# Middle attentions of a decoder kernel: position bias, maximum, reciprocal and value copies change engines

## The chip, the cores and the metric

The kernel runs on one core of a Trainium2 chip, in one launch. The metric is the device time in microseconds of one execution. Three runs of the kernel before took 1795.67, 1800.83 and 1802.89 us; the median is 1800.83 us.

## What is computed

A decoder of two layers on x (64 sequences of 64 positions, 128 channels) and a context of the same shape. Layer 0: attention, cross attention, causal attention with a mixture of 8 experts (2 per token). Layer 1: a quantised attention with a position bias, then cross attention, then causal attention with 4 experts (1 per token). The change lies in the quantised attention of layer 1 alone. For every sequence and each of 16 heads (of 8 channels) it is, in short:

```
q, k, v = fake_quant(rope(x Wq)), fake_quant(rope(x Wk)), fake_quant(x Wv)   # 8 bits, one scale per tensor
s   = q k^T / sqrt(8) + bias[h, i, j]     # causal: masked places get -1e30
p   = softmax(s)                          # over the keys j
p   = round(255 p) / 255                  # quantised with a fixed scale
y   = fake_quant(p v) Wproj
```

The scales of q, k and v need the minimum and maximum over all 4096 rows, so the stage begins only when every row is projected; the same holds for y behind it.

## The kernel before

The five engines run separate instruction streams, joined by semaphores, one set for each of four lanes. Rows are tiled by 128 (two sequences), 32 tiles, as 8 groups of 4 lanes; lane t owns the PSUM banks 2t and 2t+1 (`lo`, `hi`) and its own SBUF buffers. The phases follow each other: PH_A (layer 0's attentions and routing), PH_M0 (experts), PH_Q (projections of the quantised attention), PH_B (the middle attentions, which this change touches), PH_C (the last two attentions), PH_M1 (experts).

Within a phase every stage of a tile has a time for each engine that works on it, in the table `TIMES`, and a phase has a `BEAT`. `timetable` puts the four lanes one beat apart, wraps the times by four beats and sorts: so each engine's written order is fixed, and a stage whose time passes four beats runs one or two groups later (`late`). The numbers of the table set an order and nothing else: no engine waits for a time, each waits for semaphores, in its order. After a prologue the order is a loop over the groups.

One tile of PH_B goes like this. ACT: `quantise` (L943, three activations of 128 x 128 with scale and magic constant). DVE: `quantise` (L1629, three clamps). ACT: `centre` (L949, three). POOL: `own` (L661, keys masked per head, 128 x 512). PE: `values` (L999, brings the values to the layout of the heads, through PSUM). ACT: `values` (L955, copies them out). PE: `scores` (L1050, two sides of four matmuls; side 1 waits for side 0). Then for each half n of the heads (128 x 512 in one bank): DVE L1322 (times scale, plus bias, to SBUF), DVE L1325 (maximum), POOL L770 (subtracts the maximum), ACT L871 (exponential), DVE L1637 and L1639 (sum, reciprocal), DVE L1641 (times 255 and the reciprocal), ACT L877 (adds the magic constant, which rounds), PE L1073 (four transposes), ACT L881 (copies them out). PE L1083 weighs the values with both halves and DVE L1646 writes the result.

Ahead of PH_B stand the reduction over the partitions (POOL L759) and a chain of small DVE instructions for the scales, counted on `stat_dve`; the last of them is `sS` (L1620), the scale of the scores. ACT starts PH_B when the count reaches STAT_Y - 3. Phases A and C have the two PE pieces that the change brings to PH_B in another form: `causal_bf` is added in PSUM ahead of the scores (L1039, two bf16 matmuls with the identity), and the maximum is subtracted by a matmul with minus the identity (L1061).

## Time and profile before

| | |
|---|---|
| median of three runs | 1800.83 us (1795.67 to 1802.89) |
| profiled execution | 1804.59 us, span 1802.8 us |
| busy: PE, DVE, ACT, POOL | 1503.4, 1125.0, 892.4, 1028.8 us |
| granted clock of PE, mean | 0.83 |
| PH_B, from the first quantisation to the last result | 923.5 to 1175.0 us |

A line of the order of time gives start, duration, engine, source line, operation, operands with shapes, how many instructions are merged, and in brackets the idle time ahead of it with the one that ended it. Matmuls are pipelined: the distance of two starts says more than a duration.
### The profile page before, as it was taken

The page shows a single profiled execution, that of the slowest core. Times are in us where ns is not written, and L with a number is a line of the kernel's source. Part 1 is how long each engine was busy: PE and PEld are TensorE (multiplying, and loading weights), DVE is VectorE, ACT ScalarE, POOL GpSimd, SP SyncE. Part 2 cuts the span into 40 slices and gives each one's busy share as a digit, 9 for nine tenths or more (in the row PEclk, how much of TensorE's full clock was granted, in tenths as well). Part 3 has the DMA queues.
Part 4 walks back from the last instruction along what each step waited for, and adds up shares of the span by engine and source line. Part 5 has one row for each costly group of instructions (what it writes and reads, how often), then busy time and mean ns, then how long its engine had stood idle before and what let it go on. Part 6 is the DMA issues. An engine that isn't in the chain of part 4 may idle for free.

```text
span 1802.8 us, 47732 instructions
## 1 busy us (share of the span) xinstructions
PE 1503.4 (83%) x16142; PEld 1087.7 (60%) x16142; DVE 1125.0 (62%) x3474; ACT 892.4 (49%) x2463; POOL 1028.8 (57%) x1979
## 2 busy tenths in 40 slices
...
DMA packets 78878, 55.14 MB, mean 31 GB/s; under 512 B 17505, under 2 KB 74465, under 8 KB 78241
## 3 DMA queue, kind: packets, MB, share of 16 engines
...
q10 hardware_dynamic: 2016, 0.35, 0.1%
...
## 4 chain that ended last, share of the span: by engine, by line
PE 53%; POOL 17%; DVE 13%; issue 10%; ACT 3%; DMA 2%; SPq 1%; DVEq 0%; POOLq 0%; ACTq 0%
PE bank L1050 12%; PE bank L1073 9%; PE bank L1083 8%; PE bank L1152 4%; PE bank L999 4%; POOL rstd L640 3%; POOL scratch_out L725 3%; PE bank L1061 3%; POOL h L646 2%; PE bank L1092 2%; PE bank L1161 2%; PE bank L1022 2%; PE bank L992 2%; PE bank L1211 1%; POOL scratch_rows L701 1%
## 5 line engine op out<-in xcount | busy, mean ns | idle before, releaser
L1327 DVE TENSOR_REDUCE rmax_bf<-bank 128x8 bf16<-128x512 f32 (+1 forms) x320 | 196.1, 630 | 215.6 <-PE bank L1050 215.6
L1073 PE MATMUL bank<-ident,big 128*128 128x128 f32 x1408 | 262.5, 325 | 23.7 <-ACT big L871 21.2
L637 POOL TENSOR_TENSOR veps<-mv,eps 128x1 f32<-128x1 f32 (+1 forms) x256 | 49.1, 192 | 389.2 <-DVE mv L1295 378.7
L1083 PEld LDWEIGHTS bank<-vb,big 128*64 128x64 f32 x5632 | 214.5, 161 | 48.1 <-issue 28.7
L881 ACT ACTIVATE big<-bank 128x512 f32<-128x512 f32 (+1 forms) x384 | 209.6, 563 | 54.0 <-PE bank L1073 49.9
L1083 PE MATMUL bank<-vb,big 128*64 128x18 f32 (+1 forms) x5632 | 231.7, 230 | 4.3 <-ACT big L881 4.2
L1050 PE MATMUL bank<-kown,qk 32*64 32x256 f32 (+1 forms) x2560 | 216.6, 410 | 18.2 <-ACT vb L861 2.7
L871 ACT ACTIVATE big<-bank 128x512 f32<-128x512 f32 (+1 forms) x320 | 173.1, 554 | 109.3 <-PE bank L1061 108.4
L1073 PEld LDWEIGHTS bank<-ident,big 128*128 128x128 f32 x1408 | 197.1, 168 | 49.1 <-ACT big L871 32.7
L640 POOL TENSOR_TENSOR rstd<-veps,minus_half 128x1 f32<-128x1 f32 (+1 forms) x256 | 159.5, 623 | 20.1
L1050 PEld LDWEIGHTS bank<-kown,qk 32*64 32x64 f32 x2560 | 71.8, 141 | 150.4 <-PE bank L1050 86.7
L992 PE MATMUL bank<-ident,h 128*128 128x128 f32 x224 | 73.1, 326 | 83.2 <-DVE h L1567 41.8
L770 POOL TENSOR_TENSOR big<-big,rmax 128x512 f32<-128x512 f32 x64 | 66.7, 1043 | 124.8 <-DVE rmax L1325 124.8
L1061 PE MATMUL bank<-rmax_bf,minus_bf 128*128 128x512 bf16 (+1 forms) x320 | 122.8, 394 | 12.3 <-DVE rmax_bf L1327 12.2
L630 POOL TENSOR_TENSOR unused_pool<-eps 128x1 f32<-128x1 f32 x396 | 79.0, 200 | 74.2 <-DVE row_idx L1429 27.3
L1152 PE MATMUL bank<-hT,qkv 128*128 128x128 f32 x864 | 119.2, 282 | 0.7 <-ACT hT L911 0.7
L701 POOL DMA_INDIRECT scratch_rows<-rows_to,row_idx x96 | 100.4, 1046 | 20.2 <-issue 20.1
L1152 PEld LDWEIGHTS bank<-hT,qkv 128*128 128x128 f32 x864 | 108.5, 197 | 1.0 <-issue 0.9
L646 POOL TENSOR_SCALAR h<-xres,mv,rstd 128x128 f32<-128x128 f32 x128 | 102.0, 797 | 0.0
L1050 PE MATMUL bank<-kown,qkvq 32*64 32x256 f32 x512 | 72.2, 654 | 30.5 <-ACT vb L955 25.6
L886 ACT ACTIVATE oT<-bank 128x128 f32<-128x128 f32 x64 | 17.7, 277 | 160.6 <-PE bank L1089 160.6
L992 PEld LDWEIGHTS bank<-ident,h 128*128 128x128 f32 x224 | 34.3, 153 | 97.6 <-issue 70.3
...
## 6 DMA issues: line engine op xcount, KB each, us to landing
...
```

Source lines behind the costliest of these rows:

```text
L640: nc.gpsimd.tensor_tensor(rstd[:, t, 0:n], veps[:, t, 0:n], minus_half[:, 0:n], ALU.pow)\
L646: nc.gpsimd.tensor_scalar(dst[:, t], src[:, t], mv[:, t, 0:1], rstd[:, t, c:c + 1], ALU.subtract, ALU.mult).then_inc(S["norm"][t], 1)
L701: pool.indirect_dma_start(m["rows"], bass.IndirectOffsetOnAxis(ap=row_idx[:, use, s_:s_ + 1], axis=0), rows_out0[:, use, s_] if phase == P ...
L871: nc.scalar.activation(P_(t)[:, mine], P_(t)[:, mine] if quantised else (lo if n == "0" else hi)(t)[:, 0:half], ACT.Exp, scale=1.0 if quan ...
L881: nc.scalar.activation(PT(t)[:, mine], (lo if n == "0" else hi)(t)[:, 0:half], ACT.Copy, bias=-MAGIC if quantised else 0.0).then_inc(S["pT ...
L992: nc.tensor.transpose(hi(t)[:, 0:P], src[:, t], ident[:, :]).then_inc(S["rows_ps"][t], 1)
L1050: last = nc.tensor.matmul(bank[2 * t + n][64 * b:64 * b + 64, cols], q[rows_, 64 * b:64 * b + 64], kown[rows_, t, 0:heads // 4, 64 * b:64 ...
L1061: nc.tensor.matmul(bank[2 * t + n][:, 0:hh * T], minus_bf[:, :], rmax_bf[:, t, n * hh:(n + 1) * hh].unsqueeze(2).broadcast_to([P, hh, T]), ...
L1073: last = nc.tensor.transpose(bank[2 * t + n][:, c * P:(c + 1) * P], P_(t)[:, j * P:(j + 1) * P], ident[:, :])
L1083: last = nc.tensor.matmul(lo(t)[64 * b:64 * b + 64, j * W:(j + 1) * W], PT(t)[:, j * P + 64 * b:j * P + 64 * b + 64], vb[:, b, j], start=T ...
L1152: last = nc.tensor.matmul(bank[2 * t + i // 4][:, i % 4 * P:(i % 4 + 1) * P], expert_w[:, t, i * P:(i + 1) * P], hT[:, t], start=True, sto ...
L1327: nc.vector.tensor_reduce(rmax_bf[:, t, n * hh:(n + 1) * hh], ps, AX.X, ALU.max)\
```

## The change

The bias, once ready, is divided by the scale of the scores, bounded at -1e30 and split into three bf16 pieces whose sum carries nearly the fp32 value (seven DVE instructions ahead of DVE's part of PH_B; PE waits for them with STAT_BIAS). The pieces lie in `bias_bf`, in the space of layer 0's expert weights. In `scores` PE first adds the three pieces to both banks (six matmuls of 128 x 512), then the scores on top. DVE takes the maximum straight from PSUM, PE subtracts it (L1061's line now serves PH_B too), and ACT's exponential reads PSUM and multiplies by `sS`. DVE makes sum and reciprocal, POOL multiplies by it, ACT multiplies by 255 and rounds. `centre` is one activation for all three tensors, and DVE copies the values out of PSUM instead of ACT. The table's times for PH_B and its beat (8.3 to 6.7) are new, which gives every engine another order; the weighing is up to two groups late on PE and DVE, every other stage at most one. `NEG` is -1e30.

```diff
     "ctx_T": {PH_A: seq(1), PH_C: seq(1)},
 
     "att_ps": {PH_A: seq(3, "k", "proj", "side", "scores", "low0", "low1", "pT0", "pT1", "o"), PH_Q: seq(1, "proj"),
-               PH_B: seq(1, "proj", "side", "scores", "pT0", "pT1", "o"),
+               PH_B: seq(1, "proj", "side", "scores", "low0", "low1", "pT0", "pT1", "o"),
                PH_C: seq(1, "k", "proj", "side", "scores", "low0", "low1", "pT0", "pT1", "o")
                + [(1, e) for e in ("proj", "side", "scores", "low0", "low1", "pT0", "pT1", "o")]},
 
...
 
     "rope": {PH_Q: seq(1, "cos", "sin", "done"), PH_C: seq(1, "cos", "sin", "done")},
     "conv": {PH_C: seq(3)},
-    "quant": {PH_B: [(i, e) for e in "abc" for i in range(3)], PH_C: seq(1, "a", "b", "c")},
-
-    "soft": {PH_B: seq(1, "biased0", "biased1", "sum0", "inv0", "normed0", "sum1", "inv1", "normed1")},
+    "quant": {PH_B: [(i, e) for e in "ab" for i in range(3)] + [(0, "c")], PH_C: seq(1, "a", "b", "c")},
+
+    "soft": {PH_B: seq(1, "sum0", "inv0", "sum1", "inv1")},
     "rounded": {PH_B: seq(1, "0", "1")},
 
     "logit_ps": {PH_A: seq(1), PH_C: seq(1)},
...
 
 TABLE = {PH_M0: 26, PH_M1: 26 + 2 + 22}
 COUNTED = {PH_M0: 2, PH_M1: 26 + 2 + 2}
-STAT_Y = 15
+STAT_QKV = 12
+STAT_BIAS = STAT_QKV + 7
+STAT_Y = STAT_BIAS + 3
 W0, D0 = C, C + 1
 X1, D1 = slice(C, 2 * C), 2 * C
 ROW0, ROW1 = C + 2, 2 * C + 1
...
         ("project", 0, dict(pe=12.500, act=14.500)), ("rope", 0, dict(dve=15.400, pool=16.500)),
         ("range", 0, dict(dve=20.000))],
     PH_B: [
-        ("quantise", 0, dict(act=17.492, dve=0.000)), ("shift0", 0, dict(dve=20.776, pool=53.541)),
-        ("values", 0, dict(pe=23.502, act=37.905)), ("scores", 0, dict(pe=25.655)),
-        ("shift1", 0, dict(dve=26.552, pool=57.023)), ("normalise0", 0, dict(dve=30.345, act=57.109)),
-        ("centre", 0, dict(act=31.604)), ("normalise1", 0, dict(dve=37.005, act=57.597)),
-        ("own", 0, dict(pool=40.479)), ("turn0", 0, dict(pe=43.833, act=62.187)),
-        ("weigh", 0, dict(pe=50.939, dve=46.495)), ("turn1", 0, dict(pe=47.558, act=64.328)),
-        ("softmax0", 0, dict(act=47.631)), ("softmax1", 0, dict(act=51.446))],
+        ("quantise", 0, dict(act=0.000, dve=12.582)), ("own", 0, dict(pool=2.965)), ("centre", 0, dict(act=7.744)),
+        ("values", 0, dict(pe=14.354, dve=20.804)), ("scores", 0, dict(pe=20.646)),
+        ("shift0", 0, dict(dve=26.413, pe=21.995)), ("normalise0", 0, dict(dve=29.982, pool=22.002, act=27.485)),
+        ("normalise1", 0, dict(dve=30.881, pool=22.728, act=29.113)), ("shift1", 0, dict(dve=27.299, pe=23.773)),
+        ("softmax0", 0, dict(act=24.908)), ("softmax1", 0, dict(act=26.203)),
+        ("turn0", 0, dict(pe=29.703, act=32.439)), ("turn1", 0, dict(pe=32.039, act=33.442)),
+        ("weigh", 0, dict(pe=34.264, dve=42.612))],
     PH_C: [
         ("quantise", 0, dict(dve=0.000)), ("y_rows", 0, dict(pe=11.008, act=7.547)),
         ("y_out", 0, dict(pe=13.870, dve=8.939)), ("stats", 0, dict(dve=9.246, pool=18.139)),
...
         ("tail", 0, dict(pool=4.000)), ("store", 0, dict(pool=15.000))],
 }
 ROUTING = ("collect", "choose", "ranks", "ranked", "places", "scatter")
-BEAT = {PH_A: 17.500, PH_M0: 1.600, PH_Q: 3.000, PH_B: 8.300, PH_C: 14.000, PH_M1: 2.900}
+BEAT = {PH_A: 17.500, PH_M0: 1.600, PH_Q: 3.000, PH_B: 6.700, PH_C: 14.000, PH_M1: 2.900}
 
 
 def timetable(phase, engine):
...
         qhigh = sb("qhigh", [P, 4])
         magic = sb("magic", [P, 1])
         sS = sb("sS", [P, 1])
+        per_sS = sb("per_sS", [P, 1])
 
         bank = [ctx.enter_context(nc.psum_tensor(f"bank{i}", [P, 512], F32)) for i in range(2 * G)]
+
+        bias_bf = w["f0_w1"][:, 0:24 * T].bitcast(BF16).rearrange("p (i h k) -> p i h k", i=3, k=T)
 
         def lo(t):
             return bank[2 * t]
...
 
             def own_b(at, t):
 
-                pool.wait_ge(S["quant"][t], at("quant", 1, "c"))
+                pool.wait_ge(S["quant"][t], at("quant", 0, "c"))
                 nc.gpsimd.tensor_tensor(*own_keys(t, 16, qkvq[:, t, 1]), ALU.mult).then_inc(S["kblk"][t], 1)
 
             def add(t, dst, in0, in1):
...
                 at = counter(PH_B, r)
                 if name == "own":
                     own_b(at, t)
-                if name in ("shift0", "shift1"):
+                if name in ("normalise0", "normalise1"):
                     n = int(name[-1])
-                    pool.wait_ge(S["shift"][t], at("shift", 0, f"max{n}"))
+                    pool.wait_ge(S["soft"][t], at("soft", 0, f"inv{n}"))
                     pv = P_(t)[:, n * 512:(n + 1) * 512].rearrange("p (h k) -> p h k", k=T)
-                    nc.gpsimd.tensor_tensor(pv, pv, rmax[:, t, 8 * n:8 * n + 8].unsqueeze(2).broadcast_to([P, 8, T]),
-                                            ALU.subtract)\
+                    nc.gpsimd.tensor_tensor(pv, pv, rinv[:, t, 8 * n:8 * n + 8].unsqueeze(2).broadcast_to([P, 8, T]),
+                                            ALU.mult)\
                         .then_inc(S["pool_x"][t], 1)
 
             run(pool, "pool", PH_B, stage_b)
...
                 n = name[-1]
                 mine = slice(half * (n == "1"), half * (n == "1") + half)
                 if name in ("softmax0", "softmax1"):
-                    if quantised:
-                        act.wait_ge(S["pool_x"][t], at("pool_x", 0, n))
-                    else:
-                        act.wait_ge(S["att_ps"][t], at("att_ps", use, "low" + n))
-                    nc.scalar.activation(P_(t)[:, mine], P_(t)[:, mine] if quantised else
-                                         (lo if n == "0" else hi)(t)[:, 0:half], ACT.Exp,
-                                         scale=1.0 if quantised else float(C // heads) ** -0.5)\
+                    act.wait_ge(S["att_ps"][t], at("att_ps", use, "low" + n))
+                    nc.scalar.activation(P_(t)[:, mine], (lo if n == "0" else hi)(t)[:, 0:half], ACT.Exp,
+                                         scale=sS[:, :] if quantised else float(C // heads) ** -0.5)\
                         .then_inc(S["probs"][t], 1)
                 if name in ("normalise0", "normalise1"):
-                    act.wait_ge(S["soft"][t], at("soft", 0, "normed" + n))
-                    nc.scalar.activation(P_(t)[:, mine], P_(t)[:, mine], ACT.Copy, bias=MAGIC)\
+                    act.wait_ge(S["pool_x"][t], at("pool_x", 0, n))
+                    nc.scalar.activation(P_(t)[:, mine], P_(t)[:, mine], ACT.Identity, scale=QMAX, bias=magic[:, :])\
                         .then_inc(S["rounded"][t], 1)
                 if name in ("turn0", "turn1"):
                     act.wait_ge(S["att_ps"][t], at("att_ps", use, "pT" + n))
...
                 if name == "centre":
 
                     act.wait_ge(S["quant"][t], at("quant", 2, "b"))
-                    for i in range(3):
-                        nc.scalar.activation(qkvq[:, t, i], qkvq[:, t, i], ACT.Copy, bias=-MAGIC)\
-                            .then_inc(S["quant"][t], 1)
-                if name == "values":
-                    act.wait_ge(S["att_ps"][t], at("att_ps", 0, "proj"))
-                    for odd in range(2):
-                        half = slice(64 * odd, 64 * odd + 64)
-                        ins = nc.scalar.activation(
-                            vblocks(t, 16)[half, :, :, 9 * odd:9 * odd + 8],
-                            hi(t)[half, 2 * P:3 * P].rearrange("p (b j d) -> p b j d", b=2, d=8), ACT.Copy)
-                    ins.then_inc(S["v"][t], 1)
+                    nc.scalar.activation(qkvq[:, t], qkvq[:, t], ACT.Copy, bias=-MAGIC).then_inc(S["quant"][t], 1)
                 attention_stage(PH_B, name, use, t, at, None)
 
             def stage_c(name, use, t, r):
...
             slots(PH_M0)
             run(act, "act", PH_Q, stage_q)
 
-            act.wait_ge(stat_dve, STAT_Y - 3)
+            act.wait_ge(stat_dve, STAT_QKV)
             run(act, "act", PH_B, stage_b)
             act.wait_ge(w_layer1, 16 * len(layer1))
             twice_normed(w["f1_g1"])
...
                         pe.wait_ge(S["qk"][t], at("qk", use))
 
                     pe.wait_ge(S["v"][t], at("v", use))
+                    if phase == PH_B:
+
+                        for n in range(2):
+                            for i in range(3):
+                                nc.tensor.matmul(bank[2 * t + n][:, :], ident_bf[:, :],
+                                                 bias_bf[:, i, 8 * n:8 * n + 8, :],
+                                                 start=i == 0, stop=False, skip_group_check=True)
                     if aw["causal"]:
 
                         for n in range(2):
...
                                 last = nc.tensor.matmul(bank[2 * t + n][64 * b:64 * b + 64, cols],
                                                         q[rows_, 64 * b:64 * b + 64],
                                                         kown[rows_, t, 0:heads // 4, 64 * b:64 * b + 64],
-                                                        start=side == 0 and not aw["causal"], stop=phase == PH_B,
+                                                        start=side == 0 and not (aw["causal"] or phase == PH_B), stop=False,
                                                         skip_group_check=True)
                         last.then_inc(S["att_ps"][t], 1)
                 if name in ("shift0", "shift1"):
...
             def stage_b(name, use, t, r):
                 at = counter(PH_B, r)
                 if name == "values":
-                    pe.wait_ge(S["quant"][t], at("quant", 2, "c"))
+                    pe.wait_ge(S["quant"][t], at("quant", 0, "c"))
                     values(t, hi(t)[:, 2 * P:3 * P], ident[:, :], qkvq[:, t, 2], 16).then_inc(S["att_ps"][t], 1)
                 else:
                     attention_stage(PH_B, name, use, t, r, at, None)
...
             phase_over(pe, PH_M0)
             run(pe, "pe", PH_Q, stage_q)
             phase_over(pe, PH_Q)
+            pe.wait_ge(stat_dve, STAT_BIAS)
             run(pe, "pe", PH_B, stage_b)
             phase_over(pe, PH_B)
             run(pe, "pe", PH_C, stage_c)
...
                 if name in ("shift0", "shift1"):
                     n = int(name[-1])
                     v.wait_ge(S["att_ps"][t], at("att_ps", use, "scores"))
-                    most = rmax[:, t, n * hh:(n + 1) * hh]
                     ps = bank[2 * t + n][:, 0:hh * T].rearrange("p (h k) -> p h k", k=T)
-                    mine = P_(t)[:, n * hh * T:(n + 1) * hh * T].rearrange("p (h k) -> p h k", k=T)
-                    if phase == PH_B:
-                        nc.vector.scalar_tensor_tensor(mine, ps, sS[:, :], bias[:, 8 * n:8 * n + 8, :],
-                                                       ALU.mult, ALU.add).then_inc(S["soft"][t], 1)
-                        v.wait_ge(S["soft"][t], at("soft", 0, f"biased{n}"))
-                        nc.vector.tensor_reduce(most, mine, AX.X, ALU.max).then_inc(S["shift"][t], 1)
-                    else:
-                        nc.vector.tensor_reduce(rmax_bf[:, t, n * hh:(n + 1) * hh], ps, AX.X, ALU.max)\
-                            .then_inc(S["shift"][t], 1)
+                    nc.vector.tensor_reduce(rmax_bf[:, t, n * hh:(n + 1) * hh], ps, AX.X, ALU.max)\
+                        .then_inc(S["shift"][t], 1)
                 if name == "weigh" and phase != PH_B:
                     v.wait_ge(S["att_ps"][t], at("att_ps", use, "o"))
                     ov = lo(t)[:, 0:heads * (D + 1)].rearrange("p (h d) -> p h d", d=D + 1)
...
 
             link(nc.vector.scalar_tensor_tensor(sS[:, :], qstep[:, 0:1], 8.0 ** -0.5, qstep[:, 1:2],
                                                 ALU.mult, ALU.mult))
-            assert n[0] == STAT_Y - 3
+            assert n[0] == STAT_QKV
+
+
+            link(nc.vector.reciprocal(per_sS[:, :], sS[:, :]))
+            link(nc.vector.tensor_scalar(bias[:, :, :], bias[:, :, :], per_sS[:, :], NEG, ALU.mult, ALU.max))
+            for i in range(3):
+                link(nc.vector.tensor_copy(bias_bf[:, i], bias[:, :, :]))
+                if i < 2:
+                    link(nc.vector.tensor_tensor(bias[:, :, :], bias[:, :, :], bias_bf[:, i], ALU.subtract))
+            assert n[0] == STAT_BIAS
 
             def stage_b(name, use, t, r):
                 at = counter(PH_B, r)
...
                     for i in range(3):
                         nc.vector.tensor_scalar(qkvq[:, t, i], qkvq[:, t, i], qmagic[:, i:i + 1], qhigh[:, i:i + 1],
                                                 ALU.max, ALU.min).then_inc(S["quant"][t], 1)
+                if name == "values":
+                    v.wait_ge(S["att_ps"][t], at("att_ps", 0, "proj"))
+                    for odd in range(2):
+                        half = slice(64 * odd, 64 * odd + 64)
+                        ins = nc.vector.tensor_copy(
+                            vblocks(t, 16)[half, :, :, 9 * odd:9 * odd + 8],
+                            hi(t)[half, 2 * P:3 * P].rearrange("p (b j d) -> p b j d", b=2, d=8))
+                    ins.then_inc(S["v"][t], 1)
                 attention_stage(PH_B, name, use, t, at)
                 if name in ("normalise0", "normalise1"):
                     n = name[-1]
...
                     nc.vector.tensor_reduce(rsum[:, t, heads], pv, AX.X, ALU.add).then_inc(S["soft"][t], 1)
                     v.wait_ge(S["soft"][t], at("soft", 0, "sum" + n))
                     nc.vector.reciprocal(rinv[:, t, heads], rsum[:, t, heads]).then_inc(S["soft"][t], 1)
-                    v.wait_ge(S["soft"][t], at("soft", 0, "inv" + n))
-                    nc.vector.scalar_tensor_tensor(pv, pv, QMAX, rinv[:, t, heads].unsqueeze(2)
-                                                   .broadcast_to([P, 8, T]), ALU.mult, ALU.mult)\
-                        .then_inc(S["soft"][t], 1)
                 if name == "weigh":
                     v.wait_ge(S["att_ps"][t], at("att_ps", 0, "o"))
                     nc.vector.tensor_scalar(
```

## Rows read from the trace of the kernel before

**Rows 1.** windows: stretch, length, busy and count of PE, PEld, DVE, ACT, POOL, PEclk

```profile
923.50:1175.00 251.50, 212.63 (x2048) 143.78 (x2048) 222.63 (x448) 186.62 (x450) 111.32 (x96) 0.50 0.00 1
...
1230.50:1300.00 69.50, 64.16 (x800) 42.69 (x796) 53.35 (x192) 34.07 (x107) 38.04 (x79) 1.00 0.04 12
1300.00:1600.00 300.00, 271.79 (x2951) 184.56 (x2950) 203.61 (x741) 134.61 (x406) 162.42 (x332) 0.86 0.06 18
```

**Rows 2.** order of time, one tile of the middle attentions, PE

```profile
1029.66 2.33 PE L1050 MATMUL bank<-kown,qkvq 32*64 32x256 f32 x16 [0.77 <-ACT vb L955]
...
1031.92 1.90 PE L1083 MATMUL bank<-vb,big 128*64 128x18 f32 x32
...
1033.76 1.97 PE L1073 MATMUL bank<-ident,big 128*128 128x128 f32 x8
...
1035.66 0.70 PE L999 MATMUL bank<-ident,qkvq 128*64 128x64 f32 x8
...
1037.12 2.33 PE L1050 MATMUL bank<-kown,qkvq 32*64 32x256 f32 x16 [0.77 <-ACT vb L955]
```

**Rows 3.** groups by line and form, 984 to 1108 us: busy us, mean ns, idle before

```profile
L661 POOL TENSOR_TENSOR kown<-qkvq,own 128x512 f32<-128x512 f32 x17 | 25.3, 1488 | 0.0
L1322 DVE SCALAR_TENSOR_TENSOR big<-bank,sS,bias 128x512 f32<-128x512 f32 x34 | 25.2, 740 | 0.0
...
L1641 DVE SCALAR_TENSOR_TENSOR big<-big,rinv 128x512 f32<-128x512 f32 x33 | 24.7, 750 | 1.1
L1325 DVE TENSOR_REDUCE rmax<-big 128x8 f32<-128x512 f32 x34 | 23.3, 686 | 1.2
...
L877 ACT ACTIVATE big<-big 128x512 f32<-128x512 f32 x34 | 21.2, 624 | 6.6 <-DVE big L1641 6.6
L943 ACT ACTIVATE qkvq<-qkv,magic,qinv 128x128 f32 x50 | 20.8, 478 | 0.0
```

**Rows 4.** two source lines of ACT: duration ns min/median/max, starts, forms

```profile
L813 ACT ACTIVATE hT<-bank x128: 272/277/300, 40.3 to 1631.8; 128x128 f32<-128x128 f32 x128
...
L815 ACT ACTIVATE hT<-bank,w_f_g x64: 361/367/368, 66.4 to 674.7; 128x128 f32<-128x128 f32 x64
```

**Rows 5.** order of time of PE in layer 0, clock at 1.00

```profile
399.62 0.39 PE L1061 MATMUL bank<-rmax_bf,minus_bf 128*128 128x512 bf16 x1
399.85 0.60 PE L1073 MATMUL bank<-ident,big 128*128 128x128 f32 x4
400.38 1.11 PE L1083 MATMUL bank<-vb,big 128*64 128x18 f32 x32
401.43 0.39 PE L1061 MATMUL bank<-rmax_bf,minus_bf 128*128 128x512 bf16 x1
...
415.71 0.59 PE L1039 MATMUL bank<-causal_bf,ident_bf 128*128 128x512 bf16 x2
416.24 1.41 PE L1050 MATMUL bank<-kown,qk 32*64 32x256 f32 x16
417.58 0.39 PE L1061 MATMUL bank<-rmax_bf,minus_bf 128*128 128x512 bf16 x1
```

**Rows 6.** order of time of PE in the stage behind, clock at 0.50

```profile
1395.45 1.03 PE L1039 MATMUL bank<-causal_bf,ident_bf 128*128 128x512 bf16 x2
1396.42 2.35 PE L1050 MATMUL bank<-kown,qk 32*64 32x256 f32 x16
```

**Rows 7.** windows and order of time around a rise of the clock

```profile
1227.50:1230.00 2.50, 2.50 (x14) 2.27 (x13) 0.52 (x2) 1.29 (x3) 0.00 (x0) 0.50 0.00 0
1230.00:1232.50 2.50, 2.24 (x29) 1.76 (x30) 1.70 (x4) 1.30 (x5) 0.00 (x0) 0.86 0.00 0
...
1227.29 1.06 PE L1073 MATMUL bank<-ident,big 128*128 128x128 f32 x4
```

**Rows 8.** two source lines of DVE

```profile
L1552 DVE TENSOR_TENSOR bias<-bias,causal x1: 1226/1226/1226, 694.3 to 694.3; 128x1024 f32<-128x1024 f32 x1
...
L1498 DVE COPY qkv<-w_f_wv x36: 685/694/824, 1685.9 to 1788.4; 128x1024 f32 x36
```

## The prediction

> **What bounds the kernel now.** I read the stretches of the stage first, then the order of time inside it, then prices of the same operations elsewhere. The middle attentions run from 923.5 to 1175.0 us of the span, 251.5 us, and over all of it the granted clock is 0.50, TensorE's lower level of 1.2 GHz, while other attention stages are granted 1.00 and 0.86 on average [rows 1]. What is gained must be gained here, because nothing outside the stage is touched except a short preparation ahead of it. Per tile (32 tiles) the stretch gives PE 212.63 / 32 = 6.64 us busy, DVE 6.96, ACT 5.83, POOL 3.48.
>
> In order of time one tile follows another in 1037.12 - 1029.66 = 7.46 us [rows 2]. PE's loop is the scores (L1050), the weighing (L1083), eight transposes (L1073), the values (L999), and then 0.77 us in which it waits for ACT's copy of the values (L955). 7.46 - 0.77 = 6.69 us is work and the rest is a round trip through ACT. DVE is at 6.96 us of the same 7.46, so both stand next to each other: a relief of DVE alone would buy only the little round trip. 32 x 7.46 = 238.7 us, so filling and draining take the other 12.8 us.
>
> **The change, part by part: DVE.** Two additions of the bias (L1322, 740 ns each) and two multiplications (L1641, 750 ns) go, 2.98 us per tile [rows 3]. The maximum is now taken from PSUM; I price it as the reduction of today, 686 ns, since it is the same shape. Two copies of the values come (64 x 128 out of PSUM). No row shows DVE doing this. ACT copies 128 x 128 out of PSUM in 277 ns [rows 4], and for DVE I take 0.3 us each, bounded by 0.1 and 0.7 (the reduction over four times the columns). 6.96 - 2.98 + 0.6 = 4.6 us per tile. DVE is no bound any more, and between the bounds of the copy it still isn't (4.2 to 5.4 us).
>
> **ACT.** The copies of the values go (about 0.56 us by the 277 ns row), three centrings become one of 128 x 384 (a gain of 0 to 0.4 us that I leave out), and four activations of 128 x 512 get a scale or a bias out of a tile. 367 - 277 = 90 ns is what such an operand costs on 128 x 128 [rows 4], so +0.36. 5.83 - 0.56 + 0.36 = 5.6 us, at most, and about 5.3 with the shorter centring.
>
> **POOL.** The subtraction is exchanged for a multiplication of the same shape: 3.48 us per tile as now. Taking off L661, 1.49 us, leaves 1.0 us for each half. It gets a new place, between DVE's reciprocal and ACT's rounding.
>
> **PE.** Per tile it gains six 128 x 512 bf16 matmuls of the bias and two that subtract the maximum, none of which PE does here today. At the higher clock the neighbours show: two such matmuls 416.24 - 415.71 = 0.53 us, one of the subtractions with the next start 399.85 - 399.62 = 0.23, four transposes 0.53, the weighing 401.43 - 400.38 = 1.05, the scores 417.58 - 416.24 = 1.34 [rows 5]. The values take 0.70 at the low level [rows 2] and so between 0.35 and 0.70 here; I take 0.40. The six are 0.30 + 5 x 0.23 = 1.45. Sum at 2.4 GHz: 1.45 + 1.34 + 1.05 + 0.40 + 2 x 0.23 + 2 x 0.53 = 5.76 us. At 1.2 GHz two bf16 matmuls take 1396.42 - 1395.45 = 0.97 us [rows 6]; eight are 3.9, with the 6.69 of today 10.6, and since of a run of them the later ones are the cheaper I take 10.5 us. So PE becomes the only bound at either level, and the question is which level is granted.
>
> **The clock.** In the cross attentions that follow, the clock stood at 0.50 too. It rose at 1230 us, after a stretch in which PE was busy 2.50 of 2.50 us [rows 7]. In the middle attentions it never rose, and there PE stops in every tile. With the change PE has no reason to stop: at 10.5 us it is twice as slow as any other engine, and the values now come back from DVE while PE has five other pieces queued ahead of the scores. The stage after the rise kept 1.00 with PE busy 64.16 of 69.5 us [rows 1]. I take the rise, since the PE of the changed stage is nearer to those rows than to today's.
>
> The Trainium skill (TensorE: Matmul & The Clock Gate, Part 4: PE-mode transpose) says that transposes do not count as PE activity for the full clock. By that rule the stage might stay at 1.2 GHz, for its two transposing pieces would break the run of matmuls; the time would then be that of the first rival. The trace speaks rather against: transposes lie directly ahead of the rise [rows 7].
>
> The rise isn't there from the start: PE has been idle for the reduction over the partitions and begins at 0.50. I take two tiles at the low level, 2 x (10.5 - 5.76) = 9.5 us; ends 0 and five tiles, 24 us (the next stage begins after 1175 and its clock rose only at 1230, though with many gaps before).
>
> **Preparation.** Seven instructions come on DVE's path ahead of its first clamp, and PE waits for the last: a small reciprocal (taken as 0.2), one scaling, three copies to bf16 and two subtractions of 128 x 1024. An addition of this size took 1.23 us, a copy 0.69 [rows 8]. Low end 0.2 + 4 x 0.69 + 2 x 1.23 = 5.4, high end 0.2 + 6 x 1.23 = 7.6, taken 6.5 (two inputs cost 1.23 for certain, conversions lie between). ACT's first three activations of the stage (some 1.4 us) hide under it: 5 us net.
>
> **Order.** Does the written order hold PE up? At 2.4 GHz PE's loop is scores(t+1), weigh(t-1), values(t+2), shift0(t+1), turn0(t), shift1(t+1), turn1(t). The first turn of a tile comes 1.45 + 1.34 + 1.05 + 0.40 + 0.23 = 4.5 us after the scores ahead of it began. It needs ACT's rounding, which stands on ACT behind the copy of turn1 (0.6, it can start as the scores begin), the three quantisings (3 x 0.48) and itself (0.7; 0.62 today, and the 0.09 of a tile operand) [rows 3]: 2.7 us. The other half needs another 1.2 us (centring and rounding): 3.9 against 5.2. Its own chain (exponential 0.7, sum 0.69, reciprocal 0.2, POOL 1.0, rounding 0.7, behind the shift that precedes the scores by 0.5) takes 2.8 us from there. So there is 1.3 us to spare; no stall is charged. The weighing needs the copy of turn1, 0.6 us, and has the 2.8 us of the scores ahead of it.
>
> **The sum.** 32 x 5.76 = 184.3, preparation 5, start at the low clock 9.5, fill and drain 10 (now 12.8; shorter periods, but the way of one tile through five engines stays; bounds 8 and 13) = 208.8 against 251.5: 42.7 us less. The profiled execution took 1804.6 us (span 1802.8); 1804.6 - 42.7 = 1761.9. The median of the runs shown is 3.8 below it: 1758.
>
> **Rivals.** First, the clock stays at 0.50 in the stage. This is the one that ends slower: PE at 10.5 us per tile is the bound whatever DVE has been relieved of. 32 x 10.5 + 5 + 10 = 351 us, 99.5 more: 1900. It decides from the point where more than two plus 42.7 / 4.74 = 9, eleven of 32 tiles, run at the low clock. For it: 251 us at 0.50 with PE busy 85%. Against: the gap goes, and the rows of the rise. Chance 0.11. The page named above would add to what speaks for it.
>
> Second, the clock rises and falls as in the stretch 1300 to 1600, mean 0.86, that is 0.28 of the time at 0.50 [rows 1]. A tile then takes 1 / (0.28 / 10.5 + 0.72 / 5.76) = 6.6 us: 32 x 6.6 + 15 = 226, 25 less than now: 1775. For it: that stage is much like this one. Against: its falls come with PE idle, which here has nothing to make it so. Chance 0.17.
>
> Third, ACT becomes the bound, or its place behind the quantisings comes out over 1.3 us later than worked out. With 5.6 us it is closest to PE's 5.76. At 6.3 us per tile: 32 x 0.54 = 17 us given back, 1775. For it: the multiplication on POOL adds an engine to the way. Against: the copies that it loses. Chance 0.10.
>
> Fourth, the change does not bring what it says because DVE's removed work was hidden and added and saved PE time cancel, within 0.5%: tiles of about 7 us. Chance 0.03. The forecast itself has 0.59.
>
> **How the numbers follow.** The forecast's own ends: none of the slow start, the short preparation and fill 8 give 9.5 + 1 + 2 = 12.5 less, 1745; five slow tiles and the long ends 14.5 + 1 + 3 give 1776. The second and third rival lie about there and up to 1790; above 1795 remain the first rival and a bit of the second. Range 1744 to 1795. A measurement of this kernel can tell about 0.5% from no change. Faster 0.86 (forecast, second, third), same 0.03, slower 0.11.
>
> **What would show it.** The stage's granted clock over 0.9 from some 20 us after its start; one tile in 5.7 to 5.9 us; PE without idle time between tiles; DVE near 4.6 us per tile; PE's first bias matmul some 5 to 7 us later behind the reduction over the partitions than its first work today. Wrong it is if the clock row stays at 0.50, or if PE waits for the rounding ahead of the turns.

## The result, and the profile after

The changed kernel takes 1739.86 us (median of four runs, 1739.16 to 1747.22) against 1801.86 us of the kernel before beside it: ratio 0.9672, 95% interval 0.9637 to 0.9706. The forecast was 1758.0 with a range from 1744 to 1795, so the time lies 4 us below the range; the direction, PE as a bound of the tile and the higher clock came as forecast. Of the stage that the change touches, windows (columns as in [rows 1]):

```profile
920.78:1111.13 190.35, 175.19 (x2304) 108.00 (x2304) 173.14 (x392) 164.16 (x322) 98.93 (x96) 0.95 0.00 1
940.00:1100.00 160.00, 157.03 (x2124) 98.26 (x2120) 154.79 (x353) 146.29 (x289) 90.23 (x89) 1.00 0.00 1
```

The page's busy line:

```profile
PE 1461.8 (84%) x16398; PEld 1049.7 (60%) x16398; DVE 1076.3 (62%) x3417; ACT 871.1 (50%) x2335; POOL 1018.7 (59%) x1979
```

From the first quantisation (920.78) to the reduction behind the last result (1111.13) the stage takes 190.35 us. Between the same two instructions it was 251.6 (the window of [rows 1] has 251.5). The granted clock is 0.95 instead of 0.50. PE alone is busy 157.03 of 160 us between 940 and 1100. The stage gives 61.2 of the 65.2 us between the two spans (1802.8 and 1737.6). The other 4.0 lie outside it (2.7 ahead, 1.2 behind), where the code is the same.

One tile on PE in order of time, against [rows 2]:

```profile
1006.70 1.46 PE L1031 MATMUL bank<-w_f_w,ident_bf 128*128 128x512 bf16 x6
1008.09 1.41 PE L1048 MATMUL bank<-kown,qkvq 32*64 32x256 f32 x16
1009.43 1.11 PE L1081 MATMUL bank<-vb,big 128*64 128x18 f32 x32
1010.39 0.43 PE L990 MATMUL bank<-ident,qkvq 128*64 128x64 f32 x8
1010.76 0.39 PE L1059 MATMUL bank<-rmax_bf,minus_bf 128*128 128x512 bf16 x1
1010.99 0.60 PE L1071 MATMUL bank<-ident,big 128*128 128x128 f32 x4
1011.42 0.38 PE L1059 MATMUL bank<-rmax_bf,minus_bf 128*128 128x512 bf16 x1
1011.64 0.60 PE L1071 MATMUL bank<-ident,big 128*128 128x128 f32 x4
1012.08 1.24 PE L1031 MATMUL bank<-w_f_w,ident_bf 128*128 128x512 bf16 x5
```

No line has idle time in brackets. The distances of the starts are 1.39 (bias), 1.34 (scores), 0.96 (weighing), 0.37 (values) and twice 0.66 (subtraction and turn): 5.38 us, where a tile took 7.46. DVE and GpSimd in the same stretch:

```profile
1006.73 0.68 DVE L1645 TENSOR_REDUCE rsum<-big 128x8 f32<-128x512 f32 x1
1007.44 0.20 DVE L1647 RECIPROCAL rinv<-rsum 128x8 f32<-128x8 f32 x1
1007.60 0.69 DVE L1645 TENSOR_REDUCE rsum<-big 128x8 f32<-128x512 f32 x1
1008.32 0.20 DVE L1647 RECIPROCAL rinv<-rsum 128x8 f32<-128x8 f32 x1
1008.44 1.66 DVE L1629 TENSOR_SCALAR qkvq<-qkvq,qmagic,qhigh 128x128 f32<-128x128 f32 x3
1010.02 1.28 DVE L1318 TENSOR_REDUCE rmax_bf<-bank 128x8 bf16<-128x512 f32 x2
...
1007.72 2.04 POOL L775 TENSOR_TENSOR big<-big,rinv 128x512 f32<-128x512 f32 x2 [1.31 <-DVE rinv L1647]
```

DVE is nearly as full as PE (154.79 of the 160 us), which the prediction had not foreseen: the three clamps take 1.66 us. In the kernel before three of them took 0.86 (one 340 ns, the median of 60 between 954 and 1096 us; the next one starts a little before one has ended). The clamps' line by itself, in this tile (duration min/median/max, ns):

```profile
L1629 DVE TENSOR_SCALAR qkvq<-qkvq,qmagic,qhigh x3: 336/404/1080, 1008.4 to 1009.8; 128x128 f32<-128x128 f32 x3
```

One clamp of 0.34 us lasts 1.08. The third, which takes 0.34, starts at 1009.8, when GpSimd's second multiplication ends (1007.72 + 2.04 = 1009.76), and the long one ends 0.08 us after that. The first, of 0.40 us, ends 0.08 us after GpSimd's first multiplication (1007.72 + 1.04). So the tile may have two bounds of the same length, PE's work and a loop of DVE and GpSimd, and the experiments have to take them apart.

### The profile page after: what moved, and what is told of

Its sections match the earlier page's. It is cut to its first block, busy times and chain, and to the rows that moved or that the text cites. A ratio compares the mean times of both kernels' runs of the same rounds, so it can differ in the third digit from the quotient of the medians.

```text
span 1737.6 us, 48031 instructions
## 1 busy us (share of the span) xinstructions
PE 1461.8 (84%) x16398; PEld 1049.7 (60%) x16398; DVE 1076.3 (62%) x3417; ACT 871.1 (50%) x2335; POOL 1018.7 (59%) x1979
## 4 chain that ended last, share of the span: by engine, by line
PE 54%; POOL 17%; DVE 13%; issue 9%; DMA 2%; ACT 2%; SPq 1%; DVEq 0%; POOLq 0%; ACTq 0%
PE bank L1048 11%; PE bank L1071 7%; PE bank L1081 7%; PE bank L1150 4%; PE bank L1059 4%; POOL rstd L645 3%; POOL scratch_out L730 3%; PE bank L990 3%; PE bank L1031 3%; POOL h L651 2%; PE bank L1159 2%; PE bank L1090 2%; PE bank L983 2%; PE bank L1013 2%; PE bank L1209 1%
## 5 line engine op out<-in xcount | busy, mean ns | idle before, releaser
L1318 DVE TENSOR_REDUCE rmax_bf<-bank 128x8 bf16<-128x512 f32 (+1 forms) x384 | 237.0, 638 | 217.9 <-PE bank L1048 217.9
L1071 PE MATMUL bank<-ident,big 128*128 128x128 f32 x1408 | 238.8, 298 | 22.9 <-ACT big L873 22.1
L1081 PEld LDWEIGHTS bank<-vb,big 128*64 128x64 f32 x5632 | 189.8, 146 | 37.0 <-issue 18.8
L1071 PEld LDWEIGHTS bank<-ident,big 128*128 128x128 f32 x1408 | 180.0, 154 | 50.1 <-ACT big L873 33.6
L1081 PE MATMUL bank<-vb,big 128*64 128x18 f32 (+1 forms) x5632 | 206.6, 219 | 4.1 <-ACT big L882 4.0
L1059 PE MATMUL bank<-rmax_bf,minus_bf 128*128 128x512 bf16 (+1 forms) x384 | 147.0, 392 | 13.6 <-DVE rmax_bf L1318 13.5
L775 POOL TENSOR_TENSOR big<-big,rinv 128x512 f32<-128x512 f32 x64 | 65.5, 1043 | 49.5 <-DVE rinv L1647 49.4
L1323 DVE RECIPROCAL rinv<-bank 128x16 f32<-128x16 f32 (+1 forms) x160 | 38.9, 243 | 85.4 <-PE bank L1081 81.6
```

Of the source, the lines that this page charges most:

```text
L1059: nc.tensor.matmul(bank[2 * t + n][:, 0:hh * T], minus_bf[:, :], rmax_bf[:, t, n * hh:(n + 1) * hh].unsqueeze(2).broadcast_to([P, hh, T]), ...
L1071: last = nc.tensor.transpose(bank[2 * t + n][:, c * P:(c + 1) * P], P_(t)[:, j * P:(j + 1) * P], ident[:, :])
L1081: last = nc.tensor.matmul(lo(t)[64 * b:64 * b + 64, j * W:(j + 1) * W], PT(t)[:, j * P + 64 * b:j * P + 64 * b + 64], vb[:, b, j], start=T ...
L1318: nc.vector.tensor_reduce(rmax_bf[:, t, n * hh:(n + 1) * hh], ps, AX.X, ALU.max)\
```

## The experiments

Stage times below run from the first quantisation to the reduction over 4096, read in each trace as above. Each group of runs had its own runs of the kernel before. Since those spread by 20 us and more, the ratio of a run carries some 0.4%, and the tile and stage times of the traces are the finer measure. But each trace is of one execution: the two of the changed kernel agree within 0.1 us of the stage, the other kernels have one each, and it isn't always a typical one. The changed kernel was run beside the first runs and once more (below), not beside the later ones; there only ratios and stage times can be compared.

**The changed kernel again**, for the comparisons on the second chip: no edit.

> The changed kernel itself, to compare the others of this chip with. Expected as it was: 1739.9 us, ratio 0.967 to the kernel before, one tile of the middle attentions in 5.37 us with PE never idle, clamps 1.6 us per three.

Measured: 1742.9 us, ratio 0.9684 (0.9637 to 0.9732), stage 190.4 us, tile 5.38: the same as in the first trace.

**Does the clock alone do it?** The kernel before with six bf16 matmuls of the bias's size ahead of the scores, which overwrite them.

```diff
                     pe.wait_ge(S["v"][t], at("v", use))
+                    if phase == PH_B:
+                        for n in range(2):
+                            for i in range(3):
+                                nc.tensor.matmul(bank[2 * t + n][:, :], ident_bf[:, :],
+                                                 causal_bf[:, :].unsqueeze(1).broadcast_to([P, 8, T]),
+                                                 start=i == 0, stop=False, skip_group_check=True)
```

> The kernel before with six 128 x 512 bf16 matmuls put ahead of the scores of each middle tile; they add a mask into the banks that the scores then overwrite, so they are pure extra work. Theory: they lift the clock to 1.00, PE needs 5.0 us per tile with them against 6.7 without, DVE with its 7.2 becomes the bound, and the kernel is 0 to 10 us faster than before in spite of 192 more matmuls: 1792 to 1802 us. Rival: the clock rises only if DVE is relieved too; then it stays at 0.50, PE needs 6.7 + 2.7 + 0.8 = 10.1 us per tile, and the time is 1886 us.

Measured: ratio 0.9992 (0.9954 to 1.0031), 1800.1 us by the median of eleven, which spread from 1791 to 1841. The time goes with the granted clock of the whole execution: 0.845 in the one of 1841.15 us, 0.879 to 0.885 in those up to 1800.1 (0.82 to 0.83 in the kernel before). The profiled execution is that of 1841.15 us, the slowest, and shows both levels in one stage. PE in order of time, two windows, and DVE later on:

```profile
1032.56 2.72 PE L1039 MATMUL bank<-causal_bf,ident_bf 128*128 128x512 bf16 x6 [0.77 <-ACT vb L955]
...
1042.68 2.72 PE L1039 MATMUL bank<-causal_bf,ident_bf 128*128 128x512 bf16 x6 [0.77 <-ACT vb L955]
...
1123.64 2.72 PE L1039 MATMUL bank<-causal_bf,ident_bf 128*128 128x512 bf16 x6 [0.77 <-ACT vb L955]
1126.29 1.42 PE L1056 MATMUL bank<-kown,qkvq 32*64 32x256 f32 x16
```

```profile
1000.00:1050.00 50.00, 45.74 (x349) 25.51 (x348) 34.34 (x71) 28.99 (x70) 17.31 (x15) 0.50 0.00 0
...
1160.00:1200.00 40.00, 31.25 (x420) 18.35 (x418) 38.76 (x78) 30.83 (x78) 21.18 (x18) 1.00 0.00 1
```

```profile
1152.03 0.86 DVE L1635 TENSOR_SCALAR qkvq<-qkvq,qmagic,qhigh 128x128 f32<-128x128 f32 x3
...
1159.05 0.85 DVE L1635 TENSOR_SCALAR qkvq<-qkvq,qmagic,qhigh 128x128 f32<-128x128 f32 x3
```

At the low level a tile takes 10.12 us and PE sets it. After the rise at 1126 us it takes 7.02 (1159.05 - 1152.03), with DVE busy 38.76 of 40 us, against 7.46 in the kernel before. So the high clock without the relief of DVE is worth 0.44 us a tile, 14 us a stage at most: the matmuls alone bring nothing, and the relief is needed. The first rival of the prediction, the low clock, is real: in the profiled execution of this kernel it held 17 tiles in a row, from 954 to 1126 us.

**Does the relief alone do it?** The changed kernel without its six bias matmuls. Bias and mask are left out of the result.

```diff
-                    if phase == PH_B:
-
-                        for n in range(2):
-                            for i in range(3):
-                                nc.tensor.matmul(bank[2 * t + n][:, :], ident_bf[:, :],
...
-                                                        start=side == 0 and not (aw["causal"] or phase == PH_B), stop=False,
+                                                        start=side == 0 and not aw["causal"], stop=False,
```

> The changed kernel without the six matmuls that add the position bias in the middle attentions; the bias and its causal mask are left out of the result, the preparation on DVE stays. Theory: it is the stretch of these bf16 matmuls that lifts TensorE's clock in the stage. Without them PE has 6.7 us of today's work at the low level plus two subtractions of 0.43, 7.6 us per tile, the granted clock of the stage stays at 0.50, and the stage takes 32 x 7.6 + 18 = 261 us instead of 190: 1811 us in all. Rival: it is enough that PE has no gap in a tile; the clock then rises all the same, PE has 4.0 us per tile, another engine sets the pace at 5.1 to 5.4, and the time is 1730 to 1740 us.

Measured: 1753.25 us (four runs, 1737.59 to 1763.20; the profiled one is the longest), ratio 0.9703 (0.9642 to 0.9764), stage 203.8 us: neither of the two. The window, and PE in order of time:

```profile
950.00:1100.00 150.00, 132.95 (x1650) 88.60 (x1650) 132.93 (x302) 130.83 (x251) 78.06 (x75) 0.75 0.00 0
```

```profile
1010.07 0.39 PE L1052 MATMUL bank<-rmax_bf,minus_bf 128*128 128x512 bf16 x1 [1.24 <-DVE rmax_bf L1311]
...
1015.45 0.39 PE L1052 MATMUL bank<-rmax_bf,minus_bf 128*128 128x512 bf16 x1 [1.24 <-DVE rmax_bf L1311]
1015.67 0.99 PE L1064 MATMUL bank<-ident,big 128*128 128x128 f32 x4
```

PE waits 1.24 us for the maximum, then the clock falls (four transposes take 0.99 instead of 0.60) and later rises again: 0.75 on average. In this trace the stage is 13.5 us longer than the changed one although PE has 32 x 1.39 = 44 us less to do in it. In all four executions the granted clock of the whole was lower (0.863 to 0.876) than in all four of the changed kernel (0.884 to 0.898). That is the second rival of the prediction, in a kernel in which PE does wait.

Two things follow, and they aren't equally sure. The relief of DVE without the bias matmuls already brings most of the gain (0.9703 against 0.9672). And the bias matmuls cost no time: what they add to PE comes back, because they leave it no pause and the clock stays up. That they bring more than they cost is what the trace and the medians say (13.4 us), but the intervals of the two ratios overlap.

**Which bound holds the tile at 5.38?** First with two of the three bias pieces:

```diff
-                            for i in range(3):
+                            for i in range(2):
```

> The changed kernel with two of the three bias pieces added, four matmuls per tile instead of six (the third piece is left out). PE has 0.45 us less of its 5.38 per tile. Theory P, PE is the bound of the changed stage: the tile takes 4.95 to 5.15, the kernel 7 to 14 us less, 1726 to 1733 us. Theory D, the bound is a loop through DVE and POOL (POOL's two multiplications, in whose shadow a clamp on DVE takes 1.08 us instead of 0.34, then the maxima, the copies, the sum and the reciprocal, 5.37 us together): the tile stays at 5.37 and the time at 1740 us, while PE shows idle time of 0.4 us per tile.

```profile
1000.22 1.03 PE L1031 MATMUL bank<-w_f_w,ident_bf 128*128 128x512 bf16 x4
...
1004.28 0.39 PE L1059 MATMUL bank<-rmax_bf,minus_bf 128*128 128x512 bf16 x1 [0.38 <-DVE rmax_bf L1318]
...
1005.59 1.03 PE L1031 MATMUL bank<-w_f_w,ident_bf 128*128 128x512 bf16 x4
```

Measured: 1743.19 us, ratio 0.9686 (0.9645 to 0.9728), stage 192.0 us. The tile is 5.37 as before, and PE's saving comes back as a wait of 0.38 us for the maximum. So the loop of DVE and GpSimd holds it too. The waits have a second price: three times (at 960, 1042 and 1059 us) the clock falls for one tile, which then takes 7.06 us, and with the two shorter tiles behind it (4.93 and 5.28) each fall costs 1.1 us. Without them this stage would be a little shorter than the changed one. The granted clock of this window, 0.97, holds one of the three:

```profile
1000.00:1050.00 50.00, 46.19 (x635) 29.36 (x634) 48.13 (x110) 46.08 (x93) 27.85 (x27) 0.97 0.00 0
```

What leaving out the third piece does to the exactness of the bias isn't a subject here. Then only the clamps' place on DVE, from ahead of the maxima to ahead of the sums:

```diff
-        ("quantise", 0, dict(act=0.000, dve=12.582)), ...
+        ("quantise", 0, dict(act=0.000, dve=9.500)), ...
```

> The changed kernel with DVE's clamps of the quantisation moved in the written order from behind the sums to ahead of them, where POOL is idle in the trace. Nothing else. Both theories expect the three clamps to take 0.8 us instead of 1.6 per tile. Theory P, PE is the bound: the tile stays at 5.38 and the time at 1740 us, and DVE shows 0.7 us of idle time per tile. Theory D, the loop through DVE and POOL alone is the bound: the tile falls to 5.0 and the time to 1728 us.

Groups by form between 950 and 1100 us (mean ns behind the busy time), first of the changed kernel, then of this one:

```profile
L1629 DVE TENSOR_SCALAR qkvq<-qkvq,qmagic,qhigh 128x128 f32<-128x128 f32 x80 | 44.6, 609 | 0.0
```

```profile
L1629 DVE TENSOR_SCALAR qkvq<-qkvq,qmagic,qhigh 128x128 f32<-128x128 f32 x81 | 22.9, 339 | 0.0
```

and its window:

```profile
950.00:1100.00 150.00, 147.52 (x2017) 92.19 (x2017) 126.65 (x333) 141.72 (x275) 86.81 (x85) 1.00 0.00 1
```

Measured: 1736.38 us, ratio 0.9643 (0.9604 to 0.9683), stage 188.0 us. Clamps that don't stand beside GpSimd's multiplications take 339 ns instead of 609, DVE falls to 126.65 / 150 x 5.36 = 4.53 us per tile, and the tile stays at 5.36: now PE alone holds it. The 2.4 us of the stage lie mostly in its first tiles and its end. Neither edit by itself shortens a tile; both together:

> Two of the three bias pieces alone left the tile at 5.375 us with PE idle 0.38; moving the clamps alone left it at 5.36 with DVE idle 0.7. Theory B (PE's work and the loop of DVE and GpSimd both bound the changed tile, at the same 5.37 us): both edits together shorten it to the next bound, ACT and PE at about 5.0 us; 32 x 0.37 = 12 us less than the changed kernel, ratio to it 0.993, clock 1.00. Rival S (some other fixed round trip holds the tile at 5.37, such as ACT's order): no tile below 5.3 us, time within 3 us of the changed kernel.

```profile
1005.24 0.81 PE L1031 MATMUL bank<-w_f_w,ident_bf 128*128 128x512 bf16 x3
...
1010.17 0.81 PE L1031 MATMUL bank<-w_f_w,ident_bf 128*128 128x512 bf16 x3
```

Measured: 1727.74 us, ratio 0.9593 (0.9544 to 0.9643), stage 179.8 us, tile 4.93 us, as theory B has it. 10.6 us of the stage come from two edits that brought +1.6 and -2.4 alone. The medians say the same: +3.3 and -3.5 against the 1739.86 of the changed kernel, and -15.2 together against its 1742.9. ACT is busy 49.97 of 50 us between 1000 and 1050, and PE's own work is 5.38 - 0.45 = 4.93 us, so the tile has two bounds of nearly the same length again; they weren't taken apart.

**Two parts undone.** The multiplication back on DVE (its times for GpSimd go from the table):

```diff
                     nc.vector.reciprocal(rinv[:, t, heads], rsum[:, t, heads]).then_inc(S["soft"][t], 1)
+                    v.wait_ge(S["soft"][t], at("soft", 0, "inv" + n))
+                    nc.vector.tensor_tensor(pv, pv, rinv[:, t, heads].unsqueeze(2).broadcast_to([P, 8, T]),
+                                            ALU.mult).then_inc(S["pool_x"][t], 1)
```

> The multiplication by the reciprocal goes back from GpSimd to DVE. DVE was busy 5.27 us per tile of the changed kernel, of which 0.75 us is what its clamps take longer while GpSimd multiplies. Theory L (the clamps are stretched by GpSimd's multiplications): clamps go back to 0.85 us per three, DVE 5.27 - 0.75 + 2 x 0.75 = 6.0 us, tile 6.0 to 6.1, 32 x 0.65 = 21 us more than the changed kernel, and if PE's pauses bring the clock down, more. Rival (the clamps are slow for another reason, such as their place on DVE): clamps stay at 1.6, DVE 6.8 us, 45 us more.

Groups between 950 and 1100 us, and a window:

```profile
L1649 DVE TENSOR_TENSOR big<-big,rinv 128x512 f32<-128x512 f32 x49 | 33.9, 691 | 1.7
L1629 DVE TENSOR_SCALAR qkvq<-qkvq,qmagic,qhigh 128x128 f32<-128x128 f32 x75 | 21.3, 340 | 0.0
...
1000.00:1050.00 50.00, 46.27 (x588) 28.75 (x586) 47.34 (x115) 41.32 (x81) 8.31 (x8) 0.93 0.00 0
```

Measured: 1766.07 us, ratio 0.9794 (0.9752 to 0.9837), stage 211.9 us, 21.6 more than the changed kernel, where theory L had 21. The clamps are back at 340 ns, although they stand at their old place on DVE. So it is GpSimd's multiplications that stretch them, and still the multiplication is better off on GpSimd. The sum agrees partly by luck: at the high clock most tiles take 5.96 us, 31 x (5.96 - 5.38) = 18 us. PE now waits up to 0.53 us for the maximum, and one tile in five (7.64 us) runs partly at the low clock, which makes most of the rest.

The copies of the values back on ACT:

```diff
-        ("values", 0, dict(pe=14.354, dve=20.804)), ("scores", 0, dict(pe=20.646)),
+        ("values", 0, dict(pe=14.354, act=18.100)), ("scores", 0, dict(pe=20.646)),
```

> The copies of the values go back to ACT. ACT was busy 4.96 of 5.37 us in the changed tile and gets 2 x 0.28: 5.5 us. Theory A (ACT becomes the bound): tile 5.5 us, 32 x 0.14 = 4 us more than the changed kernel, more if the wait of PE for the copy breaks its run and with it the clock: up to 10 us. Rival D (DVE and GpSimd alone set the tile, so that taking 0.58 us from DVE helps): tile 5.36 or less, time the same or shorter than the changed kernel.

```profile
1102.32 0.52 ACT L949 ACTIVATE qkvq<-qkvq 128x384 f32<-128x384 f32 x1 [0.21 <-DVE qkvq L1637]
...
1108.15 0.52 ACT L949 ACTIVATE qkvq<-qkvq 128x384 f32<-128x384 f32 x1 [0.21 <-DVE qkvq L1637]
```

Measured: 1757.1 us, ratio 0.9755 (0.9705 to 0.9806), stage 206.9 us. ACT is the bound, as theory A says, but the price was too low: 16.5 us more than the changed stage, not 4 to 10. This tile is 5.83 us, and most are 5.83 to 5.87: 5.62 of work and 0.21 in which ACT waits for the stretched clamps, which theory A had left out. Another 2.6 us lie in the first two distances of scores (6.66 and 7.39 us instead of 6.05 and 5.39), where the clock is low for longer, and at 997 us it falls once more.

**What does the preparation cost?** The seven instructions alone, on the kernel before, into memory that nobody reads (PE waits for the last, as in the changed kernel):

```diff
+            link(nc.vector.reciprocal(w["f0_w2"][:, 8, 0:1], sS[:, :]))
+            link(nc.vector.tensor_scalar(part, bias[:, :, :], w["f0_w2"][:, 8, 0:1], NEG, ALU.mult, ALU.max))
+            for i in range(3):
+                link(nc.vector.tensor_copy(bias_bf[:, i], part))
+                if i < 2:
+                    link(nc.vector.tensor_tensor(part, part, bias_bf[:, i], ALU.subtract))
```

> The kernel before with the seven preparing instructions of DVE alone (written to memory that nobody reads; PE waits for the last). In the changed kernel they took 5.65 us and PE's first work came 4.1 us later. Theory: 4 us more than before, ratio 1.002, and in the trace the first clamp some 5.5 us later behind the reduction over the partitions than in before, minus what ACT's first activations hid (1.4 us). Rival: all of it is visible in full, 6 us or more, or nothing, because the next stages absorb it.

```profile
927.42 0.16 DVE L1621 SCALAR_TENSOR_TENSOR sS<-qstep 128x1 f32<-128x1 f32 x1
927.61 0.16 DVE L1626 RECIPROCAL w_f_w<-sS 128x1 f32<-128x1 f32 x1
...
933.31 1.63 DVE L1639 TENSOR_SCALAR qkvq<-qkvq,qmagic,qhigh 128x128 f32<-128x128 f32 x6
```

Measured: 1806.84 us, ratio 1.0014 (0.9983 to 1.0045), which can't be told from nothing; the trace can. The first clamp comes 5.70 us after the start of the stage instead of 1.37, 4.3 later. The stage is 254.4 us instead of 251.6: of the 4.3 us the filling absorbs 1.5.

**What does the slow start cost?** Fourteen matmuls of 128 x 512 on PE while DVE prepares the pieces, into a bank that is written again later:

```diff
+            pe.wait_ge(stat_dve, STAT_QKV)
+            for _i in range(14):
+                nc.tensor.matmul(bank[7][:, :], ident_bf[:, :], causal_bf[:, :].unsqueeze(1).broadcast_to([P, 8, T]),
+                                 start=True, stop=True, skip_group_check=True)
             pe.wait_ge(stat_dve, STAT_BIAS)
```

> The changed kernel with fourteen 128x512 bf16 matmuls on PE while DVE prepares the bias pieces (into a bank that is overwritten later), about 6.5 us of PE at the low clock that was idle time. Theory W (the low clock of the first tiles costs a few us): the clock is at 1.00 when the first bias matmul starts, the stage (190.4 us from the first quantising to the reduction over 4096) gets 4 to 8 us shorter, kernel 0.997 of the changed one. Rival: the pauses of the fill (PE waits for the rounded keys and values of the first tiles) bring the clock down again, nothing is gained, or PE's first work slips by the length of the matmuls, up to 1 us more.

```profile
921.32 5.61 PE L1236 MATMUL bank<-causal_bf,ident_bf 128*128 128x512 bf16 x14 [10.26 <-DVE sS L1615]
928.46 0.45 PE L990 MATMUL bank<-ident,qkvq 128*64 128x64 f32 x8 [1.53 <-ACT qkvq L949]
929.69 2.72 PE L1031 MATMUL bank<-w_f_w,ident_bf 128*128 128x512 bf16 x6 [0.78 <-DVE vb L1639]
```

Measured: 1742.6 us, ratio 0.9668 (0.9632 to 0.9705), stage 188.8 us, 1.6 less; in the time of the kernel that can't be seen. The clock did rise (the first values take 0.45 us instead of 0.70), and it was down again for the first bias matmuls (2.72 us, as without), behind waits of 1.53 and 0.78 us for the first tile's operands. The bias matmuls of the second tile then ran at the high clock (1.46 us instead of 2.63). So each theory has a part: the pauses of the filling took the rise back, and what ran ahead saved one of the two stretches at the low clock.

The same matmuls on the version with moved clamps and two pieces:

> The version with clamps moved and two bias pieces, with the fourteen matmuls ahead of the stage and the clamps' start left alone. Without them its clock rose at 951 us, 24 us into the stage, and the stage took 179.8 us; in the changed kernel the same matmuls saved 1.6 us, since the clock had risen early there by itself. Theory W (the matmuls bring the rise forward, so that two or three tiles of 9.9 us become tiles of 4.94): stage 170 to 176 us, about 5 us off the time. Rival (the pauses of the fill decide, not what ran ahead): rise near 950 us again and 180 us.

Measured: 1729.32 us, ratio 0.9591 (0.9554 to 0.9628), stage 177.3 us, 2.5 less than without. Again the gain isn't the whole: the scores of the first tile (935.39 us) take 2.35 us, the low clock's value, and only those at 948.36 take 1.41. The time is that of the version without, within the interval.

All of it, with the clamps of the first two tiles ahead of the splitting (the new lines alone; the clamps are a function now):

```diff
+            for t_ in range(2):
+                clamp(t_, 0)
             for i in range(3):
                 link(nc.vector.tensor_copy(bias_bf[:, i], bias[:, :, :]))
```

> Everything together: warm matmuls, clamps moved, two pieces, and the first two tiles' clamps ahead of the splitting of the bias. The stage was 179.8 us with clamps moved and two pieces, in which the clock rose only after 950 us. If the slow start costs what its rows say (about two tiles of 9.8 instead of 4.94 us) theory W gives 170 to 174 us for the stage, 6 to 10 less: about 0.954 of the kernel before. Rival (clock falls back in the fill): 179 us as without.

```profile
925.30 4.53 PE L1236 MATMUL bank<-causal_bf,ident_bf 128*128 128x512 bf16 x14 [10.50 <-DVE sS L1615]
934.63 0.50 PE L990 MATMUL bank<-ident,qkvq 128*64 128x64 f32 x8 [4.79 <-DVE w_f_w L1632]
```

Measured: 1736.32 us, ratio 0.9613 (0.9577 to 0.9648), stage 181.7 us: in the trace 4.5 us worse than with the clamps in their place (the intervals of the ratios overlap). PE waits for the last piece ahead of everything, the pieces now come later, and PE is idle 4.79 us behind its matmuls. The best version is the one with two pieces and moved clamps, with or without the matmuls ahead, 0.959 of the kernel before.

## Where the prediction was right, and the step that failed

**PE as a bound, and the clock: right.** PE's work fills the tile without a pause, and the clock stood at 1.00 from 940 us on. But PE was not the only bound, which the forecast had it to be (see below). The run with the matmuls alone (7.02 us a tile at the high clock, DVE full, time unchanged) shows that the relief of DVE is needed; the run with the relief alone (clock 0.75, stage 203.8) brings most of the gain.

Eight transposes per tile stand in a stretch of 160 us at 1.00. By the rule of the Trainium skill (TensorE: Matmul & The Clock Gate, Part 4: PE-mode transpose) they do not count as activity for the full clock, and the stage might have stayed at the low level. It didn't: in this mixture four transposes ran at the high clock, 0.60 us against 1.06 at the low one. Whether they count can't be told, since more than three quarters of PE's busy time here (all but 33.6 of 147.6 us between 950 and 1100) are other matmuls. The prediction's own evidence was weaker than it says: the transposes of [rows 7] are over by 1228.4, and four projections and the values stand between them and the rise after 1230.

**The price of a tile at 2.4 GHz: the step that failed.** The term was 5.76 us and measures 5.38, 32 x 0.385 = 12.3 us. Shift and turn were 0.23 + 0.53 and are 0.66 together, twice a tile, which is half of it (0.20). The weighing was 1.05 and is 0.96, the six bias matmuls 1.45 and 1.39, the values 0.40 and 0.37, the scores exact. The prediction had a nearer row: in the full row of [rows 2], at the low clock, weighing and eight transposes take 1.84 and 1.90 us; half of that, 0.92 and 0.95, is much nearer to the 0.96 and 0.87 measured than the 1.05 and 1.06 that it took (not every piece halves: the scores' 2.26 became 1.34). In [rows 5] the distances end at other pieces than in the new order (four transposes ahead of a weighing, here ahead of a bf16 matmul); whether that is the whole reason wasn't tried. The lower end of the range moved only the start and the fill and took the 5.76 as certain, and that is why the time fell out of it.

**Start, preparation and filling: the second term that was too high, 24.5 forecast, 18.3 measured** (190.35 - 32 x 5.375), 6.2 us. The preparation was 5.65 us gross (forecast 6.5) and 2.8 net by the run that has it alone, not 5; PE's first work comes 7.25 us after the start of the stage instead of 3.16. The clock's part was not two whole tiles:

```profile
929.50:932.00 2.50, 2.50 (x6) 0.69 (x6) 1.47 (x3) 2.08 (x5) 1.50 (x2) 0.50 0.00 0
932.00:932.50 0.50, 0.50 (x7) 0.27 (x8) 0.00 (x0) 0.50 (x1) 0.50 (x1) 0.65 0.00 0
932.50:935.50 3.00, 2.20 (x26) 0.71 (x18) 1.77 (x4) 0.95 (x3) 0.14 (x1) 1.00 0.00 0
935.50:939.00 3.50, 3.36 (x14) 1.04 (x14) 3.32 (x7) 2.54 (x6) 2.04 (x2) 0.54 0.00 0
939.00:941.00 2.00, 1.47 (x21) 0.64 (x18) 0.86 (x2) 1.14 (x2) 1.04 (x1) 0.96 0.04 8
```

These windows of the changed kernel show it at 0.50 for the first bias matmuls, up at 932.3, down once more for those of the second tile, and up for good at 939. The extra is 2.65 - 1.39 and 2.56 - 1.39 for the two lots of bias matmuls and 0.08 + 0.46 for the scores behind them, 3.0 us instead of 9.5. Filling and draining took the rest, 18.3 - 2.8 - 3.0 = 12.5, above the 10 forecast; it holds the last tile's second turn and weighing at the low clock (1.12 and 1.90 us instead of 0.60 and 1.11), 1.3 us. How long the start is slow is not fixed: in the version with moved clamps and two pieces the clock was low until 952 us, 25 us into the stage.

12.3 and 6.2 make 18.5, the difference between 208.8 forecast and 190.35. The time outside the stage makes the rest nearly up: by the profiled execution the forecast was 1761.9, and 1739.4 was measured, 22.5 less, of which 4.0 lie outside the stage.

**"DVE near 4.6 us, 1.3 us to spare": half wrong.** DVE's own work is as forecast, 4.53 us where the clamps stand free. In the changed kernel it is 145.41 / 150 x 5.375 = 5.21. The loop reciprocal, GpSimd's two multiplications, the end of the clamps, maxima, copies, weighing's result, sum, reciprocal closes in the same 5.37 us as PE's work, so there was nothing to spare: 0.46 us less on PE came back as 0.38 us of waiting. It cost the changed kernel no time only because the two were equal, and that is luck, not forecast. ACT and POOL were forecast too high (5.3 to 5.6 and 3.48; measured 137.70 / 150 x 5.375 = 4.93 and 3.05). POOL's masking of the keys went from 1488 ns [rows 3] to 1041.

**The third rival** (ACT becomes the bound) is what the kernel turns into as soon as ACT keeps the copies (+16.5 us a stage), or, together with PE's shortened work, once both other bounds are out of the way.
